# First layer norm's rows turned by way of HBM and 32x32 VectorE transposes instead of TensorE transposes

### What does this kernel compute?

```python
x = L0_attn_x                                    # (1, 8192, 2048) float32
q = (x @ Wq.T).reshape(B, S, 16, 128)            # k and v alike
scores = einsum('bshd,bsgd->bshg', q, k) / sqrt(128)   # over the heads of one token
out = einsum('bshg,bsgd->bshd', softmax(scores), v).reshape(B, S, 2048)
x = layernorm(x + out @ Wo.T)                    # the first norm
result = x @ base_w.T + base_b
gate = top-2 of softmax(x @ router_w.T + router_b), normalised   # 8 experts
mid = einsum('nd,edr->ner', x, lora_A) * gate[:, :, None]        # rank 16
y = result + 2 * einsum('ner,erd->nd', mid, lora_B)
return layernorm(x + y)
```

### Which lines change?

Each normalised group of 128 tokens (1 MB) is stored as it stands to an HBM tensor `y_rows` by a DMA on ScalarE's queue, loaded back over the same rows by eight DMAs on SyncE's queue in an order in which 32x32 blocks land on the partitions that they need after the transpose, and then transposed by four VectorE instructions of 128x512 elements into XR. The features stand in XR in a turned order, so the rows of the base weights, of `lora_A` and of the router are laid out in that order on the host. The identity is now added in a 64-partition, 2x32-column pattern to every weight tile of the phases with one (80 tiles instead of 40). `to_features`, `take_features` and their places are gone. ScalarE's last copy of PSUM of the phases P1 of MF waits for the first four groups.

```diff
--- before.py
+++ after.py
@@ -38,8 +38,15 @@
 SC_AT = [(MV, b // 4, (4, 7, 10, 13)[b % 4]) for b in range(16)]
-LT_AT = [(MO, 11, 5), (MO, 11, 11), (MO, 12, 5), (MO, 12, 11),
-         (MF, 1, 5), (MF, 1, 11), (MF, 2, 5), (MF, 2, 11)]
+ROWS_AT = [(MO, 10, 3), (MO, 11, 1), (MO, 11, 2), (MO, 11, 3),
+           (MF, 0, 3), (MF, 0, 3), (MF, 1, 0), (MF, 1, 1)]
+YST_AT = [(MO, 11, 0), (MO, 11, 2), (MO, 11, 3), (MO, 12, 0),
+          (MF, 1, 0), (MF, 1, 0), (MF, 1, 1), (MF, 1, 2)]
+YLD_AT = [(m * NPH + ph) * 4 + s for m, ph, s in
+          ((MO, 11, 2), (MO, 12, 0), (MO, 12, 1), (MO, 12, 2),
+           (MF, 1, 2), (MF, 1, 2), (MF, 1, 3), (MF, 2, 0))]
+TURN_AT = [(MO, 12, 0), (MO, 12, 2), (MO, 12, 3), (MO, 13, 0),
+           (MF, 2, 0), (MF, 2, 1), (MF, 2, 2), (MF, 2, 3)]
 LRA_AT = [(MF, 0, 5), (MF, 0, 8), (MF, 0, 11), (MF, 1, 8),
@@ -51,6 +58,11 @@
 NORM_AT = [(10, 3), (11, 1), (11, 2), (11, 3)]
+def at_step(table, at):
+    return [n for n, a in enumerate(table) if a == at]
@@ -86,9 +99,8 @@
-        f, s = w // 4, w % 4
-        return (f >= MF * NPH and prod(f) in (P1, P5, P6, P3, P7)
-                and s // 2 == half(f))
+        f = w // 4
+        return f >= MF * NPH and prod(f) in (P1, P5, P6, P3, P7)
@@ -323,8 +336,22 @@
+            def load_y(n):
+                sync.wait_ge(S[f"yst{n}"], 16)
+                for g in range(4):
+                    r = rows(upper_lower(MO, n // 4), n % 4)[32 * g:32 * g + 32]
+                    for k in range(2):
+                        f = k * 1024 + g * 256
+                        sync.dma_start(
+                            out=r[:, :, k * 256:(k + 1) * 256],
+                            in_=d_y[n].rearrange("(a p) f -> p a f", a=4)[:, :, f:f + 256],
+                            ).then_inc(S[f"yld{n}"], 16)
             load_first()
             for w in range(1, NPAIR):
+                for n in at_step(YLD_AT, w - 7):
+                    load_y(n)
                 for m, ph in ((MV, 10), (MO, 0)):
@@ -492,7 +519,7 @@
                 if m == MF and (ph, s) == (0, 0):
-                    pool.wait_ge(S["lt_mm"], 4)
+                    pool.wait_ge(S["lt_out"], 4)
                     pool.dma_start(out=LB_L0, in_=d_lb[:, 0:1024]).then_inc(S["lb0_ld"], 16)
@@ -550,23 +577,11 @@
-            def to_features(n, ib):
+            def low_rank_in(n, b):
+                i, tb = n // 4, n % 4
                 if n == 0:
                     pe.wait_ge(S["const_ld"], 48)
-                z = zone(MO)[2] if n < 4 else zone(MO)[0]
-                pe.wait_ge(S["ln_nrm"], n + 1)
-                for kc in range(16):
-                    a, e = kc // 4, kc % 4
-                    inst = pe.matmul(PS[:, ib * 512 + kc * 128:ib * 512 + (kc + 1) * 128],
-                                     rows(z, n % 4)[:, a, e * 128:(e + 1) * 128], I128[:],
-                                     is_transpose=True, start=(e == 0), stop=(e == 3))
-                inst.then_inc(S["lt_mm"], 1)
-            def low_rank_in(n, b):
-                i, tb = n // 4, n % 4
-                if n == 0:
                     pe.wait_ge(S["la_ld"], 16)
@@ -626,21 +640,9 @@
                     attend(b, ib + (2 if u in (8, 13) else 0))
-                if at in LT_AT:
-                    if u == 11:
-                        pe.wait_ge(S["lt_out"], LT_AT.index(at))
-                    if at == (MF, 1, 11):
-                        pe.wait_ge(S["lra_out"], 4)
-                    if at == (MF, 2, 11):
-                        pe.wait_ge(S["gt_out"], 1)
-                    to_features(LT_AT.index(at), ib)
                 if at in LRA_AT:
-                    if at == (MF, 1, 8):
-                        pe.wait_ge(S["lt_out"], 5)
                     low_rank_in(LRA_AT.index(at), ib + {5: 0, 8: 1, 11: 2}[u])
                 if at in GT_AT:
-                    if at == (MF, 2, 8):
-                        pe.wait_ge(S["lt_out"], 7)
                     mid_transposed(GT_AT.index(at), ib)
@@ -789,13 +789,11 @@
-            def take_features(n, ib):
-                act.wait_ge(S["lt_mm"], n + 1)
-                i, tb = n // 4, n % 4
-                act.copy(out=XR[:, i * 8192:(i + 1) * 8192].rearrange(
-                             "p (k t) -> p k t", k=16)[:, :, tb * 128:(tb + 1) * 128],
-                         in_=bank(ib, 4).rearrange("p (k t) -> p k t", k=16),
-                         ).then_inc(S["lt_out"], 1)
+            def store_y(n):
+                act.wait_ge(S["ln_nrm"], n + 1)
+                act.dma_start(out=d_y[n].rearrange("p (a e) -> p a e", a=4),
+                              in_=rows(upper_lower(MO, n // 4), n % 4)
+                              ).then_inc(S[f"yst{n}"], 16)
@@ -877,6 +875,8 @@
                         act.wait_ge(S[f"pst{z}{q}"], stored(z, q, m0))
+                    if m0 == MF:
+                        act.wait_ge(S["lt_out"], 4)
                     src = bank(4 * q, 4)
@@ -900,6 +900,8 @@
                     arrange_q(0)
+                for n in at_step(YST_AT, (m, ph, s)):
+                    store_y(n)
                 if m == MV and ph < 4:
@@ -951,10 +951,13 @@
                     dve.wait_ge(S[f"raw{slot_of[w]}"], 16 * load_no[w])
-                o = (2 * (w % 4) % 4) * 128
+                s, r = w % 4, slice(64 * half(w // 4), 64 * half(w // 4) + 64)
+                ones = I128[r, r].rearrange("p (g i) -> p g i", g=2)
                 for c in range(2):
-                    dg = raw(w)[:, c * 640 + o:c * 640 + o + 128]
-                    inst = dve.tensor_tensor(dg, dg, I128[:], op=ALU.add)
+                    o = (2 * s + c) * 32
+                    dg = (raw(w)[r, c * 512:(c + 1) * 512]
+                          .rearrange("p (g i) -> p g i", g=2)[:, :, o:o + 32])
+                    inst = dve.tensor_tensor(dg, dg, ones, op=ALU.add)
                 inst.then_inc(S["eye"], 1)
@@ -981,7 +984,7 @@
                     if m == MF:
-                        dve.wait_ge(S["lt_mm"], 8)
+                        dve.wait_ge(S["lt_out"], 8)
                     add(z[2], z[0]).then_inc(S["ev_dve"], 1)
@@ -1100,6 +1103,17 @@
+            def turn(n):
+                i, tb = n // 4, n % 4
+                dve.wait_ge(S[f"yld{n}"], 128)
+                xt = XR[:, i * 8192:(i + 1) * 8192].rearrange("p (k t) -> p k t", k=16)
+                r = rows(upper_lower(MO, i), tb).rearrange("p a (k c) -> p a k c", c=32)
+                for a in range(4):
+                    o = tb * 128 + a * 32
+                    inst = dve.transpose(xt[:, :, o:o + 32], r[:, a])
+                inst.then_inc(S["lt_out"], 1)
             def finish_left(tb):
@@ -1220,14 +1234,16 @@
                             moments(0, tb).then_inc(S["ln_sum"], 1)
-                    if (ph, s) in NORM_AT:
+                    if m == MF and (ph, s) in NORM_AT:
                         normalise(m, 0, NORM_AT.index((ph, s)))
                 if m == MF and ph == 0 and s in (1, 2):
                     for tb in (2 * s - 2, 2 * s - 1):
                         stats(MO, 1, tb, 1)
                         moments(1, tb).then_inc(S["ln_sum"], 1)
-                if m == MF and (ph, s) in ((0, 3), (1, 1), (1, 2), (2, 1)):
-                    normalise(MO, 1, ((0, 3), (1, 1), (1, 2), (2, 1)).index((ph, s)))
+                for n in at_step(ROWS_AT, (m, ph, s)):
+                    normalise(MO, n // 4, n % 4)
+                for n in at_step(TURN_AT, (m, ph, s)):
+                    turn(n)
                 if m == MF and (ph, s) in ((1, 3), (6, 2)):
@@ -1247,8 +1263,13 @@
-def _tiled_weight(w):
-    wt = np.asarray(w, np.float32).T
+def _turned_order():
+    kc, g, i = np.meshgrid(np.arange(16), np.arange(4), np.arange(32), indexing="ij")
+    return ((kc // 8) * 1024 + g * 256 + (kc % 8) * 32 + i).reshape(-1)
+def _tiled_weight(w, order=slice(None)):
+    wt = np.asarray(w, np.float32).T[order]
     return np.ascontiguousarray(
@@ -1258,14 +1279,15 @@
     x2 = np.ascontiguousarray(np.asarray(L0_attn_x, dtype=np.float32)[0])
-    la = np.asarray(L0_ffn_lora_A, np.float32).transpose(1, 0, 2).reshape(16, 128, 128)
-    rw = np.asarray(L0_ffn_router_w, np.float32).T.reshape(16, 128, 8)
+    order = _turned_order()
+    la = np.asarray(L0_ffn_lora_A, np.float32).transpose(1, 0, 2)[order].reshape(16, 128, 128)
+    rw = np.asarray(L0_ffn_router_w, np.float32).T[order].reshape(16, 128, 8)
     base = {
         "wq": _tiled_weight(L0_attn_Wq),
         "wk": _tiled_weight(L0_attn_Wk),
         "wv": _tiled_weight(L0_attn_Wv),
         "wo": _tiled_weight(L0_attn_Wo),
-        "bw": _tiled_weight(L0_ffn_base_w),
+        "bw": _tiled_weight(L0_ffn_base_w, order),
         "larw": np.ascontiguousarray(
```

More of the change, by code:

```diff
@@ L78, in build_nc @@
     d_v = nc.dram_tensor("v_rows", [NTOK, D], F32, kind="Internal").ap()
+    d_y = nc.dram_tensor("y_rows", [8, 128, D], F32, kind="Internal").ap()
     def prod(f):
@@ L208, in build_nc @@
                   "av_mm", "av_out", "bd_zero", "bd_fill", "ln_sum", "ln_std",
```

(22 more changed lines are left out.)

### What does the profiler show before the change?

How to read it: one execution, slowest core, us unless ns; L and a number is a source line. 1 busy time by engine, 2 the same in 40 slices (tenths; PEclk the granted TensorE clock), 3 DMA queues, 4 the chain that set the end, 5 groups by cost and what they waited for, 6 DMA issues and landing times.

```text
span 1677.4 us, 22770 instructions; the slowest of 8 cores (1671.2 to 1677.4 us)
## 1 busy us (share of the span) xinstructions
PE 1653.2 (99%) x8468; PEld 1358.5 (81%) x8468; DVE 959.9 (57%) x948; ACT 598.1 (36%) x649; POOL 224.0 (13%) x288
## 2 busy tenths in 40 slices
PE   9999999999999999989999999999999999999997
PEld 6888887888888887768888888788888887878775
DVE  3376645435856446787664342676775435568565
ACT  3333322232333224443344435333343242333222
POOL 0021212101121210010111000211220001121110
PEclk9999999999999999999999999999999999999999
DMA  9686799637779998867689655789894235676993
GB/s 291 188 210 154 224 253 255 196 101 187 187 188 261 263 268 279 279 176 184 168 201 280 183 163 151 167 230 232 210 261 120 76 95 119 164 192 162 255 223 109
DMA packets 101052, 331.42 MB, mean 198 GB/s; under 512 B 9392, under 2 KB 25792, under 8 KB 98128
## 3 DMA queue, kind: packets, MB, share of 16 engines
q0 software_dynamic: 42096, 172.66, 44.7%
q1 hardware_dynamic: 52432, 136.33, 24.9%
q10 hardware_dynamic: 6416, 20.97, 3.8%
HBM read 273.31 MB, written 54.53 MB: 195 GB/s over the span
## 4 chain that ended last, share of the span: by engine, by line
PE 90%; DVE 3%; issue 3%; DMA 1%; ACT 1%; DVEq 1%; POOL 0%; SPq 0%; ACTq 0%; POOLq 0%
PE PS L524 84%; PE PS L577 2%; PE PS L547 2%; PE PS L605 1%; DMA WR<-wq 1%; PE PS L561 1%; DVE WH L962 1%; DVE XR L1026 1%; DVE AC L975 1%; ACT SR L743 1%; PE PS L536 0%; DVE SR L1041 0%; DVE XR L1030 0%; ACT WH L718 0%; DVEq L1064 0%
## 5 line engine op out<-in xcount | busy, mean ns | idle before, releaser
L524 PE MATMUL PS<-WH,SR 128*128 128x512 f32 x4032 | 936.2, 392 | 8.2 <-DVE WH L962 4.8
L524 PEld LDWEIGHTS PS<-WH,SR 128*128 128x128 f32 x4032 | 752.5, 188 | 170.6 <-issue 16.2
L962 DVE TENSOR_TENSOR WH<-WR,WH 128x1024 fp32r<-128x1024 f32 x279 | 341.6, 1224 | 643.4 <-ACT WH L718 643.4
L524 PE MATMUL PS<-SR,WH 128*128 128x512 f32 x2664 | 606.5, 390 | 4.0 <-DVE WH L962 3.1
L718 ACT CAST WH<-WR 128x1024 fp32r<-128x1024 f32 x279 | 292.7, 1049 | 872.2 <-PE PS L524 785.0
L524 PEld LDWEIGHTS PS<-SR,WH 128*128 128x128 f32 x2664 | 500.9, 188 | 109.6 <-issue 5.5
L1041 DVE TENSOR_TENSOR SR<-XR,SR 128x1024 fp32r<-128x1024 f32 x199 | 240.6, 1220 | 36.9 <-ACT SR L743 36.7
L743 ACT CAST SR<-XR 128x1024 fp32r<-128x1024 f32 x199 | 206.1, 1048 | 85.0 <-DVE XR L1026 76.7
L975 DVE TENSOR_TENSOR AC<-AC,PS 128x2048 f32<-128x2048 f32 x69 | 155.7, 2281 | 0.0
L363 POOL DMA_DIRECT2D WR<-wv x32 | 27.6, 872 | 213.8 <-DMA WR<-wv 132.4
L363 POOL DMA_DIRECT2D WR<-wo x32 | 29.6, 944 | 191.8 <-DMA WR<-wo 97.2
(11 more groups left out here) (120 smaller groups left out, 497.0 us busy)
## 6 DMA issues: line engine op xcount, KB each, us to landing
t<-WR POOLq DMA_DIRECT2D x40, 512.0 KB, 6.0
WR<-t SPq DMA_DIRECT2D x40, 512.0 KB, 7.7
WR<-wk SPq DMA_DIRECT2D x40, 512.0 KB, 5.3
WR<-wv SPq DMA_DIRECT2D x40, 512.0 KB, 5.9
WR<-wo SPq DMA_DIRECT2D x40, 512.0 KB, 5.1
WR<-bw SPq DMA_DIRECT2D x40, 512.0 KB, 4.1
WR<-wq SPq DMA_DIRECT2D x39, 512.0 KB, 7.0
WR<-wq POOLq DMA_DIRECT2D x32, 512.0 KB, 7.8
```

The source lines that it names most:

```text
L524: inst = pe.matmul(out, stat, mov, start=(first and c == 0 and n == 0), stop=(last and c == 1 and n == 2))
L962: dve.tensor_sub(wslot(w, 1).bitcast(F32R), raw(w), wslot(w, 0).bitcast(F32R)).then_inc(S["w_lo"], 1)
```

### What were the times without the change?

| what | value |
|---|---|
| timed, median of 3 | 1686.99 us |
| profiled execution, span of its slowest core | 1677.4 us (cores 1671.2 to 1677.4) |
| PE busy | 1653.2 us, 99% |
| DVE busy | 959.9 us, 57% |
| ACT busy | 598.1 us, 36% |
| granted TensorE clock | 0.997 to 0.998 on all cores |
| HBM | 273.31 MB read, 54.53 MB written |
| chain that ended last | PE 90%, DVE 3%, issue 3%, DMA 1%, ACT 1% |

### What did the forecast say?

The prediction took TensorE, busy throughout the stretches shown, to bound the kernel: 1687 - 15.3 (transposes gone) + 1.5 (first group's stall) + 3 (DMA traffic) = 1676 us, range 1669 to 1688.

### What happened to the run time?

The kernel now needs 0.82% more time.

The changed kernel takes 1699.86 us (median of 4 runs, 1697.88 to 1702.74) against 1687.26 us for the kernel before in the same session (4 runs, 1683.85 to 1690.92). The ratio is 1.0082, 95% interval 1.0063 to 1.0101: 12.6 us slower, where 11 us faster was forecast. Some executions of these kernels fall in a slower state, in which one die or both show a lower clock; the medians and ratios given here leave them out.

What follows compares the result with a forecast made beforehand.

Steps and rivals of the forecast that it cites:

- the forecast gain: On TensorE, the 128 transposes against the identity leave its queue: 15.3 us, all on the path.
- its stall of 1.5 us: First group's VectorE transposes, 3.2 us more, end the next low part near 1261.9; TensorE needs it by about 1260.5.
- VectorE's work: 32 transposes of 128x512 added to VectorE: 0.8 us each, 3.2 us a group, 26 us in all, mostly in idle time.
- The second four groups: Their traffic comes when DMA is nearly idle and was forecast to cost nothing.
- the term for the traffic: First four groups' 8.4 MB between 1238 and 1277: VectorE waits for a load, low parts of weights late; 3 us allowed.
- The way to the other side that the prediction put first: Four groups' loads 5 us late each behind accumulating weight loads, SyncE's queue delaying weight tiles: 20 us stall, 1692 us; slower 0.11.
- SyncE's queue waiting for the stores: Part of the 20 us stall case: SyncE's queue, waiting for the stores, delays the weight tiles behind them.

### Why was the prediction wrong?

The forecast was 1676 us, faster by 11 us, and the measured change is slower by 12.6 us.

**The gain was of the kind forecast, but smaller.** The prediction took the 128 transposes' busy time of 15.3 us as the gain of a TensorE that is always busy. In TensorE's chain each group's 16 transposes take 1.75 us, so all eight are 14.0 us. With the first four groups' stores and loads left out and all else changed, the stretch with the first four groups fell by 5.9 us and the one with the second four by 4.6 us, 10.5 us in all, and the kernel took 0.9942 of the time before (1672.64 against 1680.7 us), where the forecast gain less its stall of 1.5 us is 13.8 us.

**VectorE's work was sized well for the first half and left out for the second.** The estimate was 0.8 us for a 128x512 transpose; it took 0.67 us, and four of them 2.49 us. The forecast stall of 1.5 us at the first group was 0.88 us. The second four groups were forecast to cost nothing. There TensorE waited 2.12 us on core 4 for the gates (the experts' weights), whose instructions stand behind two groups of transposes in VectorE's queue. This is most of why 4.6 and not 7.0 us (half of the 14.0) were won.

**The step that failed is the size of the term for the traffic.** The prediction saw that the engines were full until 1258 us, and that 8.4 MB needed 25 to 34 us of them, more than is free. It then allowed 3 us for it. It cost 21.4 us: the stretch from the last attention matmul on XR to the first low-rank matmul is 344.0 us without the first four groups' stores and loads and 365.4 us with them. This is the main cause of the outcome: it outweighs the 10.5 us won elsewhere (5.9 + 4.6) by 10.9 us, and the timing shows 12.6 us. With a quarter of the bytes and the same number of transfers and waits it was 3.5 us.

The prediction's own figures could have sized it. The stretches of core 4 of the kernel before (start:end, length, busy us of PE, PEld, DVE, ACT, POOL, clock; the last two figures are DMA share and GB/s):

```profile
1258.00:1276.00 18.00, 18.00 (x89) 15.13 (x88) 6.78 (x8) 6.38 (x5) 0.56 (x1) 1.00 0.44 139
1332.00:1352.00 20.00, 20.00 (x122) 17.64 (x121) 8.98 (x10) 8.71 (x9) 0.00 (x0) 1.00 0.22 72
1352.00:1372.00 20.00, 20.00 (x100) 16.77 (x99) 10.16 (x22) 11.01 (x10) 0.86 (x1) 1.00 0.36 90
1372.00:1390.00 18.00, 18.00 (x81) 13.73 (x80) 4.14 (x3) 3.97 (x3) 1.68 (x2) 1.00 0.60 135
```

In the first stretch, 1238 to 1276, with full engines to 1258, 18 x 0.56 = 10 us of engine time are free, 15 to 24 us short of the 25 to 34 needed; 21.4 us were lost. In the second, 1332 to 1390, 36 us are free, and no wait of TensorE there comes from the traffic.

**How the bytes do it, in two ways.** With stores and copies of the same size issued at the same places, but with neither VectorE nor SyncE waiting for them, the stretch still took 359.5 us. So 15.5 us of the 21.4 us come even then. On core 4 of that kernel ScalarE waited 36.5 us in all for weight tiles which the accumulating loads brought late, and TensorE 12.3 us behind it; with the traffic left out, ScalarE did not wait for a tile at all. Whether the tiles were late because the 16 engines were full or because the copies stood ahead of them in SyncE's queue was not tested. The other 5.9 us are the difference to the changed kernel, which has VectorE's wait for the loads in front of the low parts of weights; that they are this wait is argued, as no run has the wait without the bytes. The two overlap: in the changed kernel VectorE waits 24.4 us for its loads and ScalarE only 5.6 us for weights on core 4. With VectorE's transposes of the first four groups moved one to three steps later only 4.1 us were won, and TensorE's longest idle time then stood behind a late weight tile. The prediction named both, the late weights as a way to the other side, but its sum counted 3 us instead of comparing the bytes with what was free: over 75 us the core moved 14.60 MB before and 20.11 MB after, with the engines full to the end.

**The way to the other side that the prediction put first was nearly the outcome:** loads of the four groups late behind the accumulating loads, 20 us of stall and 1692 us. The prediction gave a chance of 0.11 to any slower time. One part of it was not confirmed: SyncE's queue waiting for the stores. With that wait added to the traffic that nobody waits for, the stretch took 360.1 us instead of 359.5 us.

**A term that was missing is TensorE's clock.** On core 4 TensorE was idle for 10.94 and 7.08 us. In the two 10 us stretches around the first idle time (1250 to 1270 us) the granted clock was 0.77 and 0.71, in the two around the second (1280 to 1300 us) 0.64 and 0.85, means between the levels of 2.4 GHz (1.00) and 1.2 GHz. The 72 and 108 matmuls behind these idle times took 1.8 and 2.7 us more than at full clock. 18.0 us idle and 4.5 us of slower clock make 22.5 us, which agrees with the 21.4 us and the 0.88 us that is idle without traffic too (22.3 us).

A store of 1 MB took 20.8 us to land in the full stretch and 9.6 us in the other. The Trainium skill, DMA: Bandwidth & Descriptors, section "Anatomy of one DMA — SWDGE (gpsimd) path", fits one transfer of GpSimd's path with 2.0 us plus its bytes over 436 GB/s; worked out from it, 1 MB would be an estimated 4.4 us. The stores here are on ScalarE's path and among other transfers, and the measurement decides. The same page, section "SWDGE vs HWDGE vs iDMA", says that the queues of both paths end in the same 16 engines, which go round between them. The trace agrees: accumulating loads issued by GpSimd took 13.2 instead of 9.4 us to land once ScalarE's and SyncE's transfers were in the way.

### What carries over to other kernels?

Moving work from a full TensorE to DMA and VectorE pays only where the DMA engines have room in that same stretch. Take the free time (one minus the DMA share, summed over the steps between producer and consumer), set it against the bytes, and take the whole shortfall as an estimate of the stall, as the weights' own prefetch suffers too; a whole-kernel mean of 198 GB/s says nothing on it. Here the same move gains 4.6 us where 36 us were free for 25 to 34, and loses 15.5 us net where 10 us were free. The estimate is rough: a quarter of the bytes, 6 to 8 us, would have fitted into the 10 us and still cost 3.5 us, as their first transfers met full engines.
A stretch between two marks on the bound engine settled what whole times with intervals of 0.2 to 0.3% could not: over the eight cores it spread by 0.1 us where no traffic was added to it and by up to 5.1 us where it was.

### What did the runs show that was not expected?

- A full DMA stretch is not one at the highest rate. Of the 75 us before, GpSimd's queue took 47.0% of the engines' time for 7.69 MB, 4.2 MB of them by accumulating loads, and the queue of plain loads 25.4% for 6.83 MB. That is 218 GB/s against 359 GB/s of engine time (7.69 MB over 0.470 x 75 us; 6.83 MB over 0.254 x 75 us).
- The stall grows faster than the bytes: 3.5 us for a quarter of them, 21.4 us for all.
- Issuing itself becomes slow. In the full stretch one load of a weight tile took SyncE 6.08 us to issue (1266.0 us, core 4 after); before, such an issue took 0.33 us.
- The same short idle time can be followed by either clock. In front of the gates TensorE was idle for 2.13 us on both core 0 and core 3 of the changed kernel. Behind it the same 42 matmuls took 11.42 us on core 0 and 9.80 us on core 3, at granted clocks of 0.72 and 1.00 in the first 6 us. The stretch from the first to the last low-rank matmul is 155.1 us on core 0 and 153.5 us on core 3:

```profile
1391.33 0.63 PE L600 MATMUL PS<-I,MISC 128*128 128x128 f32 x4 [2.13 <-DVE MISC L1184]
1391.71 11.42 PE L551 MATMUL PS<-WH,SR 128*128 128x512 f32 x42
```
```profile
1385.16 0.63 PE L600 MATMUL PS<-I,MISC 128*128 128x128 f32 x4 [2.13 <-DVE MISC L1184]
1385.54 9.80 PE L551 MATMUL PS<-WH,SR 128*128 128x512 f32 x42
```
